# Mixture-of-slots feed-forward: expert outputs moved by small transfers instead of being transposed twice

### What does this kernel compute?

```python
logits = jnp.einsum('sd,btd->bst', sl, tok)
dispatch_w = jax.nn.softmax(logits, axis=-1)
combine_w = jax.nn.softmax(logits, axis=-2)
y = jnp.einsum('btd,bst->bsd', xn, dispatch_w)
y = jnp.einsum('sio,bsi->bso', fc1_weight, y) + fc1_bias
y = jax.nn.gelu(y, approximate=False)
y = jnp.einsum('sio,bsi->bso', fc2_weight, y) + fc2_bias
out = jnp.einsum('bsd,bst->btd', y, combine_w)
...
h = h + ffn(layernorm(h))        # all in float32
```

### Which lines change?

The result of each turn goes from `y2` straight to its place in `y_slots` (partition = slot + 64 x half of the batch, then 16 images x 192) by four transfers on ScalarE's queue, each of 32 partitions with 768 bytes, to two partitions. `turn_back`, `take_back`, `gather_pair` and the copy to `pair_y` are gone; images are paired as (p, p + 16), so the dispatched `y` is written with a stride of 16. The last `turn` stands ahead of the `down` in front of it, and `g1T` has two buffers. The combine has four pairs of PSUM banks instead of two, and of every four pairs the second image of the last one is added by VectorE alone. The output is written by eight stores, each of two of the combine's steps, beside the one for the last token, where there were five and one.

```diff
@@ -53,7 +53,8 @@
 SAMP_CUT = (0, 4, 8, 12, KC * HT)
 PIECES = len(SAMP_CUT) - 1
 CONSTS = 7
-STORE_CUT = (0, 4, 8, 12, 14, 16)
+STORE_CUT = (0, 2, 4, 6, 8, 10, 12, 14, 16)
+ALONE = 4
 HB = B // 2
 PE_TURN = {"back_to_tokens": -1.85, "normed_transpose": 0.10, "project_queries": 0.35, "project_values": 0.55, "scores": 1.00, "attend": 1.25,
            "directions_transpose": 2.45, "logits": 2.90, "slots_transpose": 3.20, "weights_transpose": 3.65, "dispatch": 4.30}
@@ -195,11 +196,11 @@
         dT = carve(TOK, 2, 2, SLOTS)
 
         region(ffn_at, KEEP + SHARED)
-        yT = carve(DC, 2, HB, 2, SLOTS)
+        y_slots = carve(2 * SLOTS, HB, D)
         g1 = carve(128, 1, FF)
-        g1T = carve(128, 1, FT, 128)
+        g1T = carve(128, 2, FT, 128)
         y2 = carve(128, 2, D)
-        pair_y = carve(2 * SLOTS, 4, D)
+        out_part = carve(TOK, 4, D)
 
         psum = ctx.enter_context(nc.psum_tensor("psum", [128, 8 * 512], f32))
         bank = lambda n: psum[:, 512 * n:512 * n + 512]
@@ -228,10 +229,7 @@
         h1_ps = [psum[:, 1024 * q:1024 * q + 1024].rearrange("p (a n) -> p a n", n=512)[:, :, 0:FF // 2] for q in range(2)]
         h1T_ps = psum[:, 2048:2048 + FT * 128]
         y2_ps = bank(6)[:, 0:D]
-        yT_ps = bank(7)[0:DC, 0:256].rearrange("p (j n) -> p j n", j=2)
-        pair_ps = [bank(n)[:, 0:D] for n in (2, 3)]
-
-        fin_ps = [(bank(6)[0:TOK, 0:D], bank(0)[0:TOK, 0:D]), (bank(7)[0:TOK, 0:D], bank(1)[0:TOK, 0:D])]
+        fin_ps = [[bank(n)[0:TOK, 0:D] for n in pair] for pair in ((7, 0), (2, 1), (3, 4), (6, 5))]
 
         def sem(name):
             return ctx.enter_context(nc.semaphore(name))
@@ -266,7 +264,7 @@
 
         y_cleared = sem("y_cleared")
         fc1_done, gelu_done, h1T_done, h1T_taken, fc2_done, y2_done = (sem(n) for n in ("fc1_done", "gelu_done", "h1T_done", "h1T_taken", "fc2_done", "y2_done"))
-        yT_done, yT_taken, pair_done, pair_taken = sem("yT_done"), sem("yT_taken"), sem("pair_done"), sem("pair_taken")
+        y_moved = [sem("y_moved0"), sem("y_moved1")]
         fin_done, out_done, stored = sem("fin_done"), sem("out_done"), sem("stored")
         rsum2_done, out_scaled, out_added = sem("rsum2_done"), sem("out_scaled"), sem("out_added")
 
@@ -302,6 +300,10 @@
         def turns_ahead(other, name, g):
 
             return max(0, min(NG, ceil(g + PE_TURN[name] - PE_TURN[other] - 1e-6)))
+
+        def shared_among(pairs):
+
+            return pairs - pairs // ALONE
 
         block = ctx.enter_context(nc.Block())
 
@@ -391,7 +393,7 @@
                 load_chunk(n)
             for lo, hi in zip(STORE_CUT[:-1], STORE_CUT[1:]):
                 sp.wait_ge(out_done, hi)
-                sp.wait_ge(out_added, hi)
+                sp.wait_ge(out_added, shared_among(hi))
                 sp.dma_start(out[2 * lo:2 * hi, 0:TOK - 1].rearrange("b t d -> t b d"), h[0:TOK - 1, 2 * lo:2 * hi, :]).then_inc(stored, 16)
 
             sp.dma_start(out[:, TOK - 1:TOK].rearrange("b t d -> t b d"), h[TOK - 1:TOK]).then_inc(stored, 16)
@@ -652,56 +654,36 @@
                     for j in range(FT):
                         for i in slots:
                             w = down_w[chunk_of["down", 2 * q + i // 2] % RING]
-                            last = nc.tensor.matmul(y2_ps[32 * i:32 * i + 32, :], g1T[:, 0, j, 32 * i:32 * i + 32], w[:, i % 2, j, :],
+                            last = nc.tensor.matmul(y2_ps[32 * i:32 * i + 32, :], g1T[:, q % 2, j, 32 * i:32 * i + 32], w[:, i % 2, j, :],
                                                     start=False, stop=(j == FT - 1), tile_position=(0, 32 * i), skip_group_check=True)
                 last.then_inc(fc2_done, 1)
 
-            def turn_back(q):
-
-                pe.wait_ge(y2_done, q + 1)
-                if q:
-                    pe.wait_ge(yT_taken, q)
-                for j in range(2):
-                    last = nc.tensor.transpose(yT_ps[:, j, :], y2[:, q % 2, DC * j:DC * j + DC], ident)
-                last.then_inc(yT_done, 1)
-
             pe.wait_ge(ld_bias, 32)
             pe.wait_ge(y_cleared, 1)
-            for q in range(MG + 1):
-                if q:
-                    turn(q - 1)
-                if q < MG:
-                    up(q)
-                if q >= 2:
-                    turn_back(q - 2)
+            for q in range(MG):
+                up(q)
+                if q == MG - 1:
+                    turn(q)
                 if q:
                     down(q - 1)
-            turn_back(MG - 1)
-
-            pe.wait_ge(yT_taken, MG)
-
-            def gather_pair(p):
-
-                if p >= 2:
-                    pe.wait_ge(pair_taken, p - 1)
-                for j in range(2):
-                    last = nc.tensor.transpose(pair_ps[p % 2][:, DC * j:DC * j + DC], yT[:, j, p].rearrange("p b s -> p (b s)"), ident[0:DC, 0:DC])
-                last.then_inc(pair_done, 1)
+                if q < MG - 1:
+                    turn(q)
+            down(MG - 1)
+
+            for n in range(2):
+                pe.wait_ge(y_moved[n], 16 * MS * MG // 2)
 
             def combine(p):
-                pe.wait_ge(pair_taken, p + 1)
-                if p >= 2:
-                    pe.wait_ge(out_done, p - 1)
-                    pe.wait_ge(out_scaled, p - 1)
+
+                if p >= 4:
+                    pe.wait_ge(out_done, p - 3)
+                    pe.wait_ge(out_scaled, shared_among(p - 3))
                 for b in range(2):
                     rows = slice(SLOTS * b, SLOTS * b + SLOTS)
-                    last = nc.tensor.matmul(fin_ps[p % 2][b], combT[rows, p, :], pair_y[rows, p % 4, :], start=True, stop=True)
+                    last = nc.tensor.matmul(fin_ps[p % 4][b], combT[rows, p, :], y_slots[rows, p, :], start=True, stop=True)
                 last.then_inc(fin_done, 1)
 
-            gather_pair(0)
             for p in range(HB):
-                if p + 1 < HB:
-                    gather_pair(p + 1)
                 combine(p)
 
         @block.vector
@@ -872,29 +854,37 @@
             nc.vector.reciprocal(rsum2, sum2).then_inc(rsum2_done, 1)
             ve.wait_ge(rsum2_done, 1)
 
-            def add_first(p):
-                ve.wait_ge(fin_done, p + 1)
-                nc.vector.scalar_tensor_tensor(h[:, 2 * p, :], fin_ps[p % 2][0], rsum2[:, 2 * p:2 * p + 1], h[:, 2 * p, :], ALU.mult, ALU.add).then_inc(out_done, 1)
-
-            for q in range(MG):
+            def add(p, b):
+                n = 2 * p + b
+                return nc.vector.scalar_tensor_tensor(h[:, n, :], fin_ps[p % 4][b], rsum2[:, n:n + 1], h[:, n, :], ALU.mult, ALU.add)
+
+            def take_turned(q):
                 ve.wait_ge(h1T_done, q + 1)
-                if q:
-                    ve.wait_ge(fc2_done, q)
-                else:
+                if q >= 2:
+                    ve.wait_ge(fc2_done, q - 1)
+                if q == 0:
                     ve.wait_ge(s["y_done"], NG)
-                nc.vector.tensor_copy(g1T[:, 0].rearrange("p a b -> p (a b)"), h1T_ps).then_inc(h1T_taken, 1)
+                nc.vector.tensor_copy(g1T[:, q % 2].rearrange("p a b -> p (a b)"), h1T_ps).then_inc(h1T_taken, 1)
+
+            def take_slots(q):
                 ve.wait_ge(fc2_done, q + 1)
                 if q >= 2:
-                    ve.wait_ge(yT_done, q - 1)
+                    ve.wait_ge(y_moved[q % 2], 16 * MS * (q // 2))
                 nc.vector.tensor_copy(y2[:, q % 2, :], y2_ps).then_inc(y2_done, 1)
+
+            for q in range(MG - 1):
+                take_turned(q)
+                if q < MG - 2:
+                    take_slots(q)
+            take_turned(MG - 1)
+            take_slots(MG - 2)
+            take_slots(MG - 1)
             for p in range(HB):
-                ve.wait_ge(pair_done, p + 1)
-                if p >= 4:
-                    ve.wait_ge(fin_done, p - 3)
-                nc.vector.tensor_copy(pair_y[:, p % 4, :], pair_ps[p % 2]).then_inc(pair_taken, 1)
-                if p:
-                    add_first(p - 1)
-            add_first(HB - 1)
+                ve.wait_ge(fin_done, p + 1)
+                last = add(p, 0)
+                if p % ALONE == ALONE - 1:
+                    last = add(p, 1)
+                last.then_inc(out_done, 1)
 
         @block.scalar
         def _(ac):
@@ -1032,7 +1022,7 @@
 
             def take_dispatched(g):
                 ac.wait_ge(s["y_done"], g + 1)
-                now = slice(2 * g, 2 * g + 2)
+                now = slice(g, B, HB)
                 nc.scalar.activation(y_wide[:, :, now].rearrange("p s b -> p b s"), y_ps[:, :, 0, :], ACT.Copy)
                 for odd in range(2):
                     rows = slice(NARROW * odd, NARROW * odd + NARROW)
@@ -1045,12 +1035,12 @@
                 stage(g)
 
 
-            def take_back(q):
-                ac.wait_ge(yT_done, q + 1)
-                for j in range(2):
```

(32 more changed lines are left out.)

### What does the profiler show before the change?

The page is one execution under the profiler, slowest core; times in us unless marked ns, Lnnn a source line. Parts: engine busy times, 40 slices in busy tenths (PEclk is TensorE's granted clock), DMA queues, the critical chain, the costliest instruction groups (busy, mean ns, idle before and its releaser), DMA issues.

```text
span 490.4 us, 9404 instructions
## 1 busy us (share of the span) xinstructions
PE 425.1 (87%) x3634; PEld 300.8 (61%) x3634; DVE 242.7 (49%) x517; ACT 159.3 (32%) x470; POOL 153.5 (31%) x304
## 2 busy tenths in 40 slices
PE   6998897997899599999999988899988776777895
PEld 3446564876585399999999975355444443344552
DVE  0187996899982458776867751021121111111253
ACT  1176103063013337666676663212211111112122
POOL 0047775677750235454544440000000000000042
PEclk9999998899999579999999995999998999989955
DMA  8962044720024698000002040599999999999234
GB/s 271 367 222 67 1 162 141 249 99 2 3 98 132 225 424 363 1 3 1 2 1 98 2 170 26 204 420 425 419 421 420 422 424 421 422 421 422 88 106 121
DMA packets 27231, 101.58 MB, mean 207 GB/s; under 512 B 4527, under 2 KB 15793, under 8 KB 18353
## 3 DMA queue, kind: packets, MB, share of 16 engines
q1 hardware_dynamic: 25457, 100.81, 52.8%
q0 software_dynamic: 1728, 0.16, 0.7%
HBM read 92.25 MB, written 8.70 MB: 206 GB/s over the span
## 4 chain that ended last, share of the span: by engine, by line
PE 63%; DVE 13%; DMA 13%; ACT 4%; issue 3%; SPq 2%; POOL 1%; POOLq 0%; DVEq 0%; ACTq 0%
DMA arena<-weights 12%; DVE arena L754 8%; PE psum L514 6%; PE psum L632 6%; PE psum L436 5%; PE psum L524 5%; PE psum L655 4%; PE psum L611 4%; PE psum L418 4%; PE psum L444 4%; PE psum L406 3%; DVE psum L751 3%; PE psum L535 3%; PE psum L698 3%; PE psum L563 3%
## 5 line engine op out<-in xcount | busy, mean ns | idle before, releaser
L418 PE MATMUL psum<-arena 128*128 128x128 f32 x540 | 65.0, 281 | 13.4 <-DVE arena L754 9.8
L418 PEld LDWEIGHTS psum<-arena 128*128 128x128 f32 x540 | 62.2, 151 | 18.4 <-DVE arena L754 11.9
L754 DVE TENSOR_TENSOR arena<-arena,psum 128x2304 f32<-128x2304 f32 x27 | 68.9, 2553 | 7.5 <-PE psum L418 6.7
L1266 POOL TENSOR_TENSOR arena<-arena 113x192 f32<-113x192 f32 x16 | 9.4, 588 | 183.1 <-ACT arena L1074 183.1
L889 DVE COPY arena<-psum 128x192 f32<-128x192 f32 x16 | 5.7, 358 | 121.1 <-PE psum L655 121.1
L611 PE MATMUL psum<-arena 128*32 128x384 f32 (+1 forms) x384 | 37.3, 458 | 20.5 <-issue 18.8
L1062 ACT ACTIVATE arena<-psum 128x768 f32<-128x768 f32 x16 | 13.0, 811 | 121.9 <-PE psum L632 121.8
L632 PE MATMUL psum<-arena 128*32 128x384 f32 x512 | 51.2, 517 | 0.0
L655 PE MATMUL psum<-arena 128*32 128x192 f32 x768 | 35.6, 327 | 6.0 <-DMA arena<-weights 6.0
L655 PEld LDWEIGHTS psum<-arena 128*32 128x32 f32 x768 | 27.2, 110 | 12.7 <-issue 8.4
L632 PEld LDWEIGHTS psum<-arena 128*32 128x32 f32 x512 | 19.3, 116 | 25.4 <-issue 25.4
(11 more groups left out here) (156 smaller groups left out, 745.5 us busy)
## 6 DMA issues: line engine op xcount, KB each, us to landing
arena<-weights SPq DMA_DIRECT2D x64, 1152.0 KB, 24.4
far_d<-arena SPq DMA_DIRECT2D x3, 1152.0 KB, 8.4
arena<-far_d SPq DMA_DIRECT2D x3, 1152.0 KB, 5.1
arena<-x_halo SPq DMA_DIRECT2D x2, 1296.0 KB, 11.4
arena<-x_cols SPq DMA_DIRECT2D x2, 1152.0 KB, 7.4
off_d<-arena SPq DMA_DIRECT2D x3, 768.0 KB, 4.6
out<-arena SPq DMA_DIRECT2D x3, 672.0 KB, 4.1
arena<-txt SPq DMA_DIRECT2D x1, 1848.0 KB
```

Of the source, the lines that this page charges most:

```text
L418: last = nc.tensor.matmul(acc[:, 128 * n:128 * n + 128], piece(c, wt, slice(128 * half, 128 * half + 128)), ident, is_transpose=True, star ...
L754: nc.vector.tensor_tensor(pixels(prod_v[:, n % PRODS]), window(ck, i, j), bcast_c(tap_w), ALU.mult).then_inc(prod_v_done, 1)
```

### How fast was the old version?

| | |
|---|---|
| median time | 492.09 us |
| profiled execution: time, span | 492.17 us, 490.4 us |
| TensorE busy | 425.1 us (87%) |
| VectorE / ScalarE / GpSimd busy | 242.7 / 159.3 / 153.5 us |
| granted TensorE clock, mean | 0.928 of full speed |
| DMA | 101.58 MB, mean 207 GB/s |
| the span in 40 slices: GB/s from slice 26 (306 us) on | 420 425 419 421 420 422 424 421 422 421 422 88 106 121 |
| the span in 40 slices: busy tenths of TensorE from slice 26 on | 99888776777895 |

### What happened to the run time?

The kernel now needs 8.8% more time.

The changed kernel takes 534.74 us (median of four runs, 533.83 to 536.12) against 491.66 us: 1.0877 times as long, with a 95% interval of 1.0846 to 1.0907. The prediction had 489.7 us.

A forecast was written before the change was run, and what follows sets the result against it. The DMA engines were to bound the weight stage, one chain the rest, with TensorE pacing the combine. Terms 4.5 - 1.4 + 1.0 - 6.5 = -2.4 us gave 489.7 us, range 486.0 to 494.0.

The forecast's parts named there:

- the 4.5 us of the forecast: Weight stage: moving 14 of 16 turns' outputs, 1.38 MB, through the busy DMA engines was to add 4.5 us.
- a transfer's price by its bytes: Weight stage: 1.38 MB at 422 GB/s gives 3.3 us, at the output stores' 238 or 283 GB/s 4.9; taken +4.5.
- The strongest way to the other side: Weight stage: half-used engines or a held y2 buffer lose 10 us, 495 us in all; slower by over 0.5% had 0.21.
- The second mechanism: Weight stage: the small transfers' landing holds back a y2 buffer; 10 us lost, shared with the engines being used half as well.
- the last turn ahead of the fc2: Behind the last weights: transposes and copy (0.82, 0.97 us) move ahead, a copy of about 0.4 joins the chain: -1.4 us.
- From the last fc2 to the first combine: Between these two: 2.4 us becomes 3.4, from a copy of 0.37, four issues and a landing of about 2.7: +1.0 us.
- The combine: forecast -6.5: Combine: 13 or 14 transpose pairs at 0.51 us leave TensorE's half-clock chain, -6.9 us, 0.4 given back for higher-clock pairs.
- the forecast had 5.5: From the last fc2's end to the kernel's end: +1.0 us before the first combine and -6.5 us in the combine.
- the 6.9 of the forecast: All terms but the weight-stage transfers: -1.4 us last turn, +1.0 to the first combine, -6.5 in the combine.

### Why was the prediction wrong?

**The main cause.** The transfers cost 50.6 us, not the 4.5 us of the forecast: with those of turns 0 to 13 left out, and all else of the change in place, the kernel took 484.15 us instead of 534.74. The destination of each transfer has only two partitions, and it ran on only two of the sixteen DMA engines: 2,176 packets are 64 x (32 pieces + 2 signals), and alone on the DMA engines the queue filled about an eighth of them (11.4%). On these two engines every weight chunk has its share too. The weights' pieces and the small ones took turns, mostly one by one, so a backlogged transfer took 5.4 to 5.8 us, the four of a turn some 22 us, and a landing 26 to 36 us, where a turn's own weights need some 11 us (four chunks of 1.18 MB at 422 GB/s). The same bytes in the same 768-byte pieces, with each transfer cut into two of 16 rows to one partition so that all sixteen engines took part, gave 503.52 us: that brings back 31 of the 51 us.

**Where the 50.6 us lie.** In the profiled spans, 534.2 against 480.9 us, the last weights arrive 30.0 us later (488.1 against 458.1), and the last fc2 ends 26.4 us behind them instead of 3.3, another 23.1. The first part is close to what the small pieces took on the two engines: by the trace's DMA records 1,320 of them and their signals ran before the last weights landed, 56.1 us of engine time, 28.0 us on each of the two. All sixteen engines were busy together for 142 us of the weight stage, against 140 without the transfers; the rest is time in which most of them stood idle. The second part is work that was held: TensorE stood behind VectorE, which waited 132.9 us in seven pieces for landings, so two more turns were still to do when the last weights were there. Six buffers for y2 in place of two took VectorE's wait away and won only 8 us (526.79): where ScalarE's queue was backlogged each of its issues then took 5.4 to 5.8 us with the GELU behind it, and the last weights came just as late (487.4, 29.3 us; the small pieces had taken 29.4 us of each of the two engines). The late landings are therefore a symptom of the two overloaded engines, not a matter of too few buffers. Nor is it the depth of the weights' queue: with at most three chunks under way the longest wait was the same 24.7 us, and the one time taken 532.63 us (the last weights 27.9 us late, 27.7 us of small pieces on each engine).

**The step that failed: a transfer's price by its bytes.** The forecast took 1.38 MB, divided by 422 or 283 GB/s, and so spread them over sixteen engines; the rate had been read off the output stores. The average was about right and the limit was elsewhere: in the profile after, the queue has 1.0% of the DMA time (5.3 us on each of sixteen engines), but this time lies on two engines. Even evenly spread the price was too low by a factor of about four. Cut for sixteen engines the transfers made the last weights 17.3 us late, while the weights' own packets took 13.0 us more of each engine's time; issued by GpSimd it was 26.0 us late, with 19.0 us more.

**The strongest way to the other side was named and mis-sized.** It had transfers to only two partitions use the engines half as well, or their landings hold back a y2 buffer, and let the stream lose 10 us for it, 495 us in all. The second mechanism is in the trace, but no row was used for its size. With sixteen pieces in a row on one engine, each behind a 0.35 us piece of the weights, four transfers are over 20 us, which is more than twice a turn of about 9 us (sixteen turns in the 147 us from 310 to 457).

**Nothing won by the last turn ahead of the fc2 (forecast -1.4).** The forecast took the last turn's transposes and their copy off the chain. Without the transfers of turns 0 to 13 the last fc2 ended at 461.4 us, against 461.2 before. The transposes and their copy did leave their place, but the last GELU lost its cover: TensorE waited 0.92 us for it and 0.57 us for the copy between the two last fc2.

**From the last fc2 to the first combine: forecast +1.0, measured +2.3.** It went from 2.4 to 4.6 us. The landing was near the forecast's 2.7 us (2.45), but its sum left only some 0.3 us for four issues. The three ahead of the last one take ScalarE 0.52 us each, one after another.

**The combine: forecast -6.5, measured -12.** Before, its matmuls and transposes took from 463.5 to 483.9 us; after, 519.1 to 527.4. The forecast took out the transposes (0.51 us a pair) and so kept the 0.92 us that the four matmuls of a pair had on the chain. The kernel before, a step of its chain and a window:

```profile
477.20 0.92 PE psum L698 x4
```

```profile
472.00:478.00 6.00, 6.00 (x28) 2.99 (x24) 3.10 (x8) 1.69 (x4) 2.46 (x5) 0.50 0.45 131
```

The kernel after, two windows, and ScalarE's scalings of two pairs in a row:

```profile
519.00:521.00 2.00, 1.89 (x12) 1.92 (x14) 0.65 (x2) 0.65 (x2) 0.31 (x1) 0.50 0.00 0
...
525.00:527.00 2.00, 1.93 (x22) 1.31 (x21) 2.00 (x8) 1.54 (x6) 1.85 (x5) 1.00 0.93 261
```

```profile
520.77 0.42 ACT L1066 ACTIVATE arena<-psum,arena 113x192 f32<-113x192 f32 x1 [0.16 <-PE psum L683]
521.41 0.42 ACT L1066 ACTIVATE arena<-psum,arena 113x192 f32<-113x192 f32 x1 [0.22 <-PE psum L683]
```

The first number behind the comma is TensorE's busy time with its instructions, the third from the end the granted clock. At the same half clock as before (0.50) a pair goes by every 0.64 us (520.77 to 521.41), not 0.92. So the 0.92 us were not the matmuls' own pace; that they had contained the filling and draining between transposes and matmuls is the likely reason, which no run shows by itself. From 524 us on the clock is granted in full (1.00), where before it had stayed at 0.50 from 466 us to the end of the combine. So the part behind the last fc2 took 19.7 us instead of 29.2, a gain of 9.5 where the forecast had 5.5. The whole rest of the change is worth 7 us, near the 6.9 of the forecast by luck: the combine gained more than forecast, and the last turn and the way to the first combine less. The transfers cost seven times that.

**What stays open.** Why the weights' packets take longer beside small pieces (5 to 7% more engine time) was measured, not explained. How the 50.6 us divide between the two engines' own load and the held turns is read from spans and DMA records only; no run has one without the other.

### What carries over to other kernels?

Before a transfer is put beside a stream that fills the DMA engines, count the engines on which it runs, from the completion signals of a similar one in the page's packets, and the pieces that each has to serve in a row. Pieces x (own time + one piece of the stream), for all the transfers that come together, is an estimate of their landing, and it has to be shorter than the period in which they come. Here that is 4 x 16 x (0.04 + 0.35) = 25 us against a turn of about 9 us. The shape of the transfer decided the number of engines: a destination of two partitions got two, and the same rows sent to one partition at a time got sixteen. When a landing is late, look first at whether the queue keeps up at all; more buffers help only if it does. And when work between matmuls goes away, what is left by subtraction (0.92 us a pair here) can be more than their own pace (0.64).

### What did the runs show of the hardware beyond what was expected?

- A 24 KB transfer to two partitions used two of sixteen DMA engines (2 signals each); the same bytes to one partition at a time, as two transfers of 16 rows, used sixteen (16 signals each).
- On a shared engine two queues took turns, mostly piece by piece: 768-byte pieces started every 0.39 us beside pieces of 9,216 bytes (12 packets in 2 us on two engines), against 96 packets in 2 us when they were alone.
- While ScalarE's queue could not keep up, it held the engine that issued: 5.4 to 5.8 us per issue, against 0.52 us when it was free, with the GELU behind it.
- 1.57 MB of small pieces inside a saturated stream lengthened the other queue's packets: 258.2 us of each engine's time (with 56 of the 64 transfers left out) became 271.2 (ScalarE's queue, sixteen engines) and 277.2 (GpSimd's queue).
